# A fourth buffer and an earlier load for the gathered rows of both expert FFNs

**Trace summary.** One profiled execution on the slowest core, in us unless ns is written; L12 is line 12 of the kernel. 1 busy time (PEld: TensorE's weight loads), 2 busy tenths in 40 slices (PEclk: granted clock), 3 DMA queues, 4 the chain that ended last, 5 costly groups with the idle time before them and its releaser, 6 DMA issues. The chain is left out here.

```text
span 3587.3 us, 59171 instructions
## 1 busy us (share of the span) xinstructions
PE 2909.1 (81%) x17712; PEld 2207.3 (62%) x17728; DVE 2241.6 (62%) x5557; ACT 1611.2 (45%) x3092; POOL 1405.0 (39%) x1606
## 2 busy tenths in 40 slices
PE   6989898889977698988558888888888748888883
PEld 4556555555545477877546666666666637777772
DVE  8778778777747767754435566566565534545454
ACT  3554545545542255656424443434334336545551
POOL 2323223233230744451253233454552335534446
PEclk9999999999997799999879999999999969989997
DMA  1211212112113466676522112332331267766665
GB/s 63 78 44 49 79 49 73 50 49 78 41 53 115 149 233 210 232 257 224 181 82 65 57 56 83 95 100 89 102 104 59 87 217 260 245 214 222 236 231 162
DMA packets 206295, 454.65 MB, mean 127 GB/s; under 512 B 28305, under 2 KB 119569, under 8 KB 204945
## 3 DMA queue, kind: packets, MB, share of 16 engines
q1 hardware_dynamic: 156816, 316.37, 25.9%
q0 software_dynamic: 49152, 134.28, 11.4%
HBM read 215.15 MB, written 234.88 MB: 125 GB/s over the span
## 5 line engine op out<-in xcount | busy, mean ns | idle before, releaser
L370 POOL TENSOR_SCALAR_AFFINE_SELECT a_pt<-a_pt 128x512 f32<-128x512 f32 (+1 forms) x320 | 178.3, 557 | 691.0 <-ACT a_pt L470 690.3
L1723 POOL DMA_INDIRECT b_yg<-made,k_picks x256 | 249.0, 973 | 402.7 <-DVE b_xin L1874 332.4
L1024 POOL DMA_INDIRECT slots<-f_xn,k_picks x256 | 256.1, 1000 | 308.5 <-DVE k_picks L1342 126.2
L470 ACT ACTIVATE a_pt<-a_S 128x384 f32<-128x384 f32 (+3 forms) x640 | 254.7, 452 | 261.0 <-PE a_S L767 257.4
L2460 POOL DMA_INDIRECT f_yg<-made,k_picks x256 | 256.0, 1000 | 278.3 <-PE f_XT L2641 181.1
L617 DVE TENSOR_REDUCE a_mx<-a_FB 128x2 f32<-128x384 f32 (+4 forms) x512 | 275.9, 590 | 51.9 <-PE a_FB L745 36.3
L2187 PE MATMUL b_FB<-b_xh,b_wl 128*128 128x512 f32 x384 | 166.8, 434 | 135.9 <-DVE b_xl L2110 119.6
L1733 POOL DMA_INDIRECT slots<-b_staged,k_picks x192 | 190.7, 993 | 181.7 <-PE b_FB L2189 72.4
L739 PE MATMUL a_FB<-a_kb,a_qb 128*128 128x192 bf16 (+4 forms) x1008 | 200.9, 264 | 59.1 <-DVE a_mx L617 51.5
L767 PE MATMUL a_S<-a_qs,a_ks 97*128 97x384 f32 (+3 forms) x640 | 181.6, 362 | 34.2 <-ACT a_pt L470 20.0
L2641 PE MATMUL f_XT<-k_ident,f_xg 128*128 128x128 f32 x640 | 100.1, 307 | 128.3 <-DMA f_xg<-slots 119.4
(11 more groups left out here) (395 smaller groups left out, 7870.1 us busy)
## 6 DMA issues: line engine op xcount, KB each, us to landing
f_xg<-slots SPq DMA_DIRECT2D x160, 512.0 KB, 5.3
made<-f_ye SPq DMA_DIRECT2D x160, 512.0 KB, 3.6
slots<-a_zeros SPq DMA_DIRECT2D x16, 2560.0 KB, 9.2
a_xin<-in_x SPq DMA_DIRECT2D x16, 512.0 KB, 10.1
x_after_a<-a_xres SPq DMA_DIRECT2D x16, 512.0 KB, 2.9
f_xin<-x_after_a SPq DMA_DIRECT2D x16, 512.0 KB, 4.7
f_wexp<-in_w_exp SPq DMA_DIRECT2D x8, 1024.0 KB, 13.1
bases<-f_xin SPq DMA_DIRECT2D x16, 512.0 KB, 4.2
```

The lines of the kernel that those rows point to most:

```text
L470: nc.scalar.activation(pt[:, u % 4, b * w:(b + 1) * w], S[:, s_bank[2 * u + b], 0:w], ACT.Exp).then_inc(e_done, 1)
L1024: nc.gpsimd.indirect_dma_start(out=slots[s // BATCH][:, :], out_offset=bass.IndirectOffsetOnAxis(ap=picks[:, i:i + 1], axis=0), in_=xn[:, ...
L1723: nc.gpsimd.indirect_dma_start(out=yg[:, b, k, :], out_offset=None, in_=made[s // BATCH][:, :], in_offset=bass.IndirectOffsetOnAxis(ap=rou ...
```

**Starting point.**

| what | value |
|---|---|
| time, median of 3 runs | 3590.61 us (3590.11 to 3605.91) |
| the profiled execution | 3589.05 us, span 3587.3 us |
| PE busy | 2909.1 us (81%) |
| DVE, ACT, POOL busy | 2241.6, 1611.2, 1405.0 us |
| transposes of the first FFN (L1463), first and last start | 1255.1 and 1751.4 us |
| transposes of the second FFN (L2641), first and last start | 2908.5 and 3482.0 us |
| load of a step's rows, issue to landing, min, median, max | 3.6, 5.3, 18.0 us |
| chain that ended last: loads of the rows (`f_xg<-slots`) | 6.5% of the span |

**Reference program.**

```python
def ffn(hidden_states, Wg, bias_corr, W1, W2, Ws1, Ws2):   # H 256, I 128, E 16, TOPK 4
    flat = hidden_states.reshape(-1, h)
    scores = sigmoid(flat @ Wg.T)
    topk_idx, topk_w = _route(scores, bias_corr)            # 4 of 16 experts for each token
    cw = zeros((T, E)).at[arange(T)[:, None], topk_idx].add(topk_w)
    hid = relu2(einsum('th,eih->eti', flat, W1))
    y = einsum('eti,ehi->eth', hid, W2)
    out = einsum('eth,te->th', y, cw)
    shared = relu2(flat @ Ws1.T) @ Ws2.T
    return out + shared
x = x + ffn(layernorm(x), ...)                              # after attention A, and again after attention B
```

**Modification.**

`xg` has four buffers in place of three in both FFNs, and in step v SyncE begins the load for step v+3 in place of v+2. The place of the load in SyncE's order within a step is the same, and so is the number of transfers. `phase_e` has one more load ahead of its loop.

```diff
 # phase_f
-    XIN, XN, XG, WT = 4, 7, 3, 3
+    XIN, XN, XG, WT = 4, 7, 4, 3
...
                         load_x(j + 2)
-                    if 0 <= v + 2 < NV:
-                        load_tiles(v + 2)
+                    if 0 <= v + 3 < NV:
+                        load_tiles(v + 3)
                     if 0 <= v - 1 < NV:
                         store_tiles(v - 1)
...
 # phase_e
-    XS, XG, WT, YG = 2, 3, 3, TB
+    XS, XG, WT, YG = 2, 4, 3, TB
...
                 load_tiles(1)
+                load_tiles(2)
                 for T in range(NT):
                     v, w = T - E_AT, T - C_AT
-                    if 0 <= v and v + 2 < NV:
-                        load_tiles(v + 2)
+                    if 0 <= v and v + 3 < NV:
+                        load_tiles(v + 3)
                     if 0 <= v - 1 < NV:
                         store_tiles(v - 1)
```

**After the run.** The kernel takes 3412.77 us (median of 8 runs, 3405.75 to 3419.12) where the kernel before took 3595.18 us in the same comparison. The profiled execution took 3411.87 us, with a span of 3410.1 us.

The account below looks back on a forecast made before the run. The prediction took TensorE in both FFNs to be bound by the arrival of rows: 99 us of waits plus 20 us for the clock, less 19 us for new waits, 100 us less, 3490 us, between 3455 and 3545 us.

Parts of the forecast that it names:

- The main cause: Both FFNs: TensorE waits for rows because SyncE issues loads behind an earlier step's store; one step more removes nearly all waits.
- 132 us at most: Both FFNs: row waits that could go, 48.0 us in the first plus 84.1 us in the second, without the longest of each.
- three quarters of it: Both FFNs: the part of the 132 us of row waits counted as gained, 99 us.
- the first step that failed: Second FFN: at 294 GB/s its 117.97 MB want 401 us, so its 500 us can't shrink by more than about 99 us.
- The new waits: Near the 294 GB/s rate, stores and gathers land later and become waits of their own; 19 us taken off the gain.
- The slow work behind a wait: Second FFN: products 1.3 us slower behind a third to a half of 38 waits, 15 to 25 us; 20 us counted.
- The other side: Early loads block SyncE on scatters, or waits move to stores and gathers: some 20 us more, 3610 us; slower given 0.02.

**Why the forecast of 100 us less fell short of the 182 us.**

**The main cause held.** The kernel is faster because TensorE no longer waits for its gathered rows: these waits fell by 131.3 us, and TensorE's busy time by another 54.1 us. The forecast said that TensorE waits for gathered rows because SyncE issues each load behind the store of an earlier step, with too little time to land, and that one step more removes the wait. The load begun three steps ahead alone, with the old three buffers, gave 3411.29 us against 3591.63 us; the fourth buffer alone gave 3589.71 us. The earlier place of the load in SyncE's program is the whole cause; the fourth buffer is worth nothing here. The forecast had already said that the buffer's release held no load back.

**The waits: 132 us at most was the right pool, and three quarters of it was wrong.** The trace of before had 185.1 us of waits for rows, of which 53.0 us, taken for the starts of the two FFNs, were left out. After the change 53.8 us remain, and 131.3 us are gone, all but nothing of what could go. The quarter held back, some 33 us, was for traffic, and this is the first step that failed: the forecast took the best slices of before, 294 GB/s, for what the DMA system can move, and concluded that a stretch of 500 us in the second FFN can't shrink by more than about 99 us. The kernel after moves 304 GB/s as a mean over 379 us, in single slices 382 GB/s; at that mean the 117.97 MB of the old stretch want 388 us, 112 us less than 500. With the 19 us for new waits, the forecast set aside 52 us for traffic. The slices of before showed what was asked for, since TensorE spent part of that time waiting for rows; they were no ceiling. The Trainium skill's page "HBM Reference", section "Specifications (TRN2)", says that a core that streams alone reaches well above its share of about 358 GB/s; the slice of 382 GB/s agrees.

**The new waits: 19 us were taken off, and about 9 us came.** PE's idle time in both FFNs fell by 39.5 + 83.0 = 122.5 us where the waits for rows fell by 131.3 us. Of these 8.8 us, 7.9 us are longer waits of the first FFN for the copies of its transposes (12.2 to 20.1 us). Stores and gathers did not become waits: in the second FFN VectorE waited 44.4 us for gathered rows before and 44.9 us after.

**The slow work behind a wait: right in kind, too small.** This is the second step that failed. The forecast put 15 to 25 us, then 20 us, on the slower products behind a wait, from one step in which they took 3.24 us where 1.95 us is usual, and counted them behind a third to a half of the second FFN's waits. TensorE's busy time fell by 54.1 us. Six rows of PE's timeline in the second FFN before show what the one step had not:

```profile
2966.59 1.09 PE L2641 MATMUL f_XT<-k_ident,f_xg 128*128 128x128 f32 x8 [1.63 <-DMA f_xg<-slots]
2967.51 1.95 PE L2653 MATMUL f_Z<-f_xe,f_wt 128*128 128x128 f32 x16
...
3139.90 1.97 PE L2641 MATMUL f_XT<-k_ident,f_xg 128*128 128x128 f32 x8 [3.87 <-DMA f_xg<-slots]
3141.66 3.62 PE L2653 MATMUL f_Z<-f_xe,f_wt 128*128 128x128 f32 x16
...
3341.60 1.09 PE L2641 MATMUL f_XT<-k_ident,f_xg 128*128 128x128 f32 x8 [3.50 <-DMA f_xg<-slots]
3342.53 1.95 PE L2653 MATMUL f_Z<-f_xe,f_wt 128*128 128x128 f32 x16
```

A wait of 1.63 us left the work behind it at its usual length. One of 3.87 us was followed by transposes of 1.97 and products of 3.62 us, 0.88 + 1.67 = 2.5 us more than usual, not 1.3 us: the transposes, and not the products alone, ran at the lower of the clock's two levels (granted clock 0.50 from 3139.9 to 3145.3 us). The length of a wait alone does not settle it, since one of 3.50 us was followed by work of the usual length. In the whole stage, the work behind 17 of the 38 waits was slow; these waits were 2.03 to 4.22 us long, the other 21 were 0.28 to 3.50 us. So the share of the waits was as forecast, and the price of one was too low: set against the same groups in the kernel after, this slow work comes to some 33 us, about 2 us for each of the 17 (an estimate).

The granted clock of the second FFN was 0.92 before and is 0.98 after. With 16 useless transposes ahead of the rows of 24 of its steps, and nothing else changed, it was 0.99, the useful work took some 34 us less in the profiled run, and the kernel took 3562.55 us against 3591.63 us. That puts most of the second FFN's 40.9 us on the clock. The Trainium skill's page "TensorE: Matmul & The Clock Gate", section "HAM oscillation — how this bites in real kernels", describes this pattern, a wait for a transfer in each round and a slow group of products behind it; the 17 waits with slow work behind them agree, the other 21 do not show it.

A second part of the busy time is no clock at all, and the forecast put nothing on it. Groups that follow one another without a wait overlap in the records: in the kernel after, the transposes at 3006.50 us take 1.04 us and begin 0.17 us before the products ahead of them are done (3003.05 + 3.62 = 3006.67 us). Behind a wait they take 1.09 us with nothing ahead to overlap, 1.09 - (1.04 - 0.17) = 0.22 us more. An estimate from that is 81 waits at 0.22 us, 18 us: over 8 us in the second FFN and over 9 us in the first. In the first FFN the waits were at most 2.4 us each behind the start, its clock was 0.98 before and after, and its busy time fell by only 13.2 us; what makes up the rest there, some 4 us, stays open.

**The sum.** Forecast: 99 us of waits and 20 us of clock, less 19 us of new waits, 100 us. Measured in the two traces: 131.3 us of waits and 54.1 us of busy time, less 8.8 us of other idle time, 176.6 us. The 76.6 us between them are 32.3 us too little of the waits, 34.1 us too little of the busy time, and 10.2 us too much for new waits. Of the 34.1 us some 13 us are slow work priced too low and some 18 us the lost overlap (both estimates).

**The other side did not come.** Slower, at 3610 us, needed SyncE to be blocked by late scatters or the waits to move to stores and gathers. Behind the start of the first FFN SyncE waited for scatters once, for 1.4 us; the second shows no such wait. In the first FFN the waits for rows behind the start are 0.7 us, and in the second TensorE stood still for 0.6 us of 379 us.

**What to carry to other kernels.**

When an engine waits for loads, read when each load was issued against when its data was wanted, and what the issuing engine had to pass first: here an earlier place in one queue's program gave everything and the extra buffer nothing. The traffic of a kernel that waits shows what was asked of the DMA system, not what it can give: here the best slice of before was 294 GB/s, and the mean after is 304 GB/s, so that slice was no cap on the gain. Price a wait on TensorE at the wait and the slow work behind it, and count that over all the waits of a stage, not from one step: here 17 of 38 waits had slow work behind them, about 2 us each, where the one step looked at had shown 1.3 us.

**What the runs showed that was not expected.**

Useless work can pay: 384 more transposes, 45.8 us of TensorE's time, made the kernel 29 us faster, because they filled waits and the granted clock rose from 0.92 to 0.99 in that stretch. And a DMA system at a share of 0.89 and 304 GB/s still landed transfers almost as soon as at 0.69: the median store of results took 4.1 us in the second FFN's middle after and 3.7 us before, the median gather 5.2 us after and 5.7 us before.
